# A mixture-of-experts kernel on one core: a drain, the base of a tile list, and the order of stores

**Profile.** The page is one execution under the profiler, slowest core; times in us unless marked ns, Lnnn a source line. Parts: engine busy times, 40 slices in busy tenths (PEclk is TensorE's granted clock), DMA queues, the critical chain, the costliest instruction groups (busy, mean ns, idle before and its releaser), DMA issues.

```text
span 235.7 us, 4056 instructions
## 1 busy us (share of the span) xinstructions
PE 203.8 (86%) x1259; PEld 175.3 (74%) x1259; DVE 166.6 (71%) x558; ACT 143.4 (61%) x259; POOL 166.9 (71%) x180
## 2 busy tenths in 40 slices
PE   7999999998898684699999999999999999798200
PEld 3899999997797463588878888888978889686100
DVE  1269999998766883359999999997587666455520
ACT  3768978875556745246776666776569764554200
POOL 5437777877777777745766877787777778777730
PEclk9999999999999999599999999999999999999955
DMA  5899793532278811997849777657897589978970
GB/s 172 248 319 285 233 286 95 136 118 85 87 272 278 318 60 34 332 343 271 330 161 356 268 271 254 255 185 250 298 375 266 217 279 332 394 236 253 313 255 0
DMA packets 25799, 56.11 MB, mean 238 GB/s; under 512 B 4872, under 2 KB 11280, under 8 KB 23218
## 3 DMA queue, kind: packets, MB, share of 16 engines
q1 hardware_dynamic: 20800, 47.27, 58.6%
q0 software_dynamic: 4544, 8.54, 10.4%
q10 hardware_dynamic: 434, 0.06, 0.2%
HBM read 22.76 MB, written 13.02 MB: 152 GB/s over the span
## 4 chain that ended last, share of the span: by engine, by line
POOL 35%; DVE 20%; issue 19%; PE 15%; DMA 6%; SPq 1%; POOLq 0%; DVEq 0%
POOL results L527 25%; POOL slots L519 10%; PE dd L983 5%; PE hp L966 3%; DVE hs L854 2%; DVE ffn L841 2%; DMA results<-rows,back_row 2%; DMA z<-results 2%; PE hp L969 2%; PE hp L1010 1%; DVE top_exp L692 1%; DMA picked<-slots 1%; PE misc L1043 1%; DVE rows L867 1%; DMA slots<-y_rows,slot 1%
## 5 line engine op out<-in xcount | busy, mean ns | idle before, releaser
L527 POOL DMA_INDIRECT results<-rows,back_row x78 | 94.1, 1206 | 31.1 <-issue 23.7
L519 POOL DMA_INDIRECT slots<-y_rows,slot x64 | 66.9, 1045 | 25.7 <-issue 18.9
L1033 PE MATMUL hp<-xs,w 128*128 128x512 f32 x192 | 50.5, 398 | 1.6 <-DVE xs L848 1.6
L854 DVE TENSOR_TENSOR hs<-hs_raw,hs 128x1024 fp32r<-128x1024 f32 x36 | 43.9, 1221 | 10.0 <-ACT hs L596 9.8
L588 ACT ACTIVATE hs_raw<-hp 128x1024 f32<-128x1024 f32 x32 | 32.8, 1025 | 29.3 <-PE hp L1033 29.3
L1033 PEld LDWEIGHTS hp<-xs,w 128*128 128x128 f32 x192 | 36.2, 191 | 9.9 <-issue 2.0
L596 ACT ACTIVATE hs<-hs_raw 128x1024 fp32r<-128x1024 f32 x36 | 38.2, 1061 | 0.6
L983 PE MATMUL dd<-cond,hs_raw 128*128 128x128 f32 x256 | 35.5, 282 | 0.0
L983 PEld LDWEIGHTS dd<-cond,hs_raw 128*128 128x128 f32 x256 | 31.6, 192 | 0.3 <-issue 0.2
L545 ACT ACTIVATE hs_raw<-hp,fc_bias 128x256 f32<-128x256 f32 x64 | 26.0, 468 | 4.1 <-PE hp L969 2.2
L1043 PE MATMUL misc<-hs,w 128*128 128x512 f32 x96 | 27.4, 423 | 0.0
(11 more groups left out here) (154 smaller groups left out, 294.2 us busy)
## 6 DMA issues: line engine op xcount, KB each, us to landing
w<-ffn SPq DMA_DIRECT2D x20, 1024.0 KB, 5.3
picked<-slots SPq DMA_DIRECT2D x16, 264.0 KB, 3.2
ffn_raw<-in_wT SPq DMA_DIRECT2D x8, 512.0 KB, 5.8
z<-results SPq DMA_DIRECT2D x8, 512.0 KB, 4.9
cond<-in_cexpT SPq DMA_DIRECT2D x32, 80.0 KB, 2.4
x_rows<-in_x SPq DMA_DIRECT2D x1, 2048.0 KB, 11.7
out<-z SPq DMA_DIRECT2D x8, 256.0 KB, 4.6
xs_raw<-in_xT SPq DMA_DIRECT2D x7, 256.0 KB, 5.1
```

Of the source, the lines that this page charges most:

```text
L519: pool.indirect_dma_start(out=slots, out_offset=bass.IndirectOffsetOnAxis(ap=slot[:, p, n:n + 1], axis=0), in_=y_rows[:, p % YB, k, r, :], ...
L527: pool.indirect_dma_start(out=results, out_offset=bass.IndirectOffsetOnAxis(ap=back_row[:, t, r:r + 1], axis=0), in_=rows[:, t % RB, r, :] ...
L854: dve.tensor_tensor(hs[:, u, 1, g, :], hs_raw[:, u, 1, g, :], hs[:, u, 0, g, :].bitcast(F32), ALU.subtract).then_inc(c_lo, 1)
L1033: mm = pe.matmul(hp[:, g, n * TILE:(n + 1) * TILE], w[:, t % WB, 0, part, f * P:(f + 1) * P], xs[:, (NP + t) % XB, v, :], start=m == 0, st ...
```

**Old kernel.**

- time, median of 3 runs: 238.14 us (237.66 to 239.77)
- profiled execution, its time: 237.69 us
- its span: 235.7 us
- mean granted clock of TensorE: 0.961
- busy in the span: PE 203.8 us, DVE 166.6, ACT 143.4, POOL 166.9

**Task.**

```python
h = gelu(einsum('bnd,hd->bnh', x, fc1_w) + fc1_b)            # x: 32 x 128 x 128
shared = einsum('bnh,sh->bns', h, fc2_w) + fc2_b             # 96 columns
We, be = experts_w[indices], experts_b[indices]              # one of 16 per sequence
y = concatenate([shared, einsum('bnh,bph->bnp', h, We) + be[:, None, :]], -1)

top_v, top_i = top_k(y.reshape(-1, 128) @ router_w.T, 2)     # 4096 tokens, 8 experts
routing_w = softmax(top_v, -1)
for e in range(8):
    w_e = sum(where(top_i == e, routing_w, 0.0), -1)
    out = out + gelu(xf @ expert_w1[e].T) @ expert_w2[e].T * w_e[:, None]
return x + out
```

**Modification.** The block is opened with `no_gpsimd_drain=True`. List 1 holds tiles 3 to 5 instead of 3 to 6 and rests on pieces 0 to 12 (26 sequences); tile 6 goes to the third list, which now has ten wide tiles. Both early lists are made within the loop over the pieces, ahead of `choose` and `mark`. On PE `rank(LAST)` moves behind the first tile's whole upper layer, on DVE `place_pairs(LAST)` moves behind the first `tile_low`. SP reads the end counts and issues the fillers among tiles 3 to 5 instead of 4 to 6. The stores of chunks 0 to 3 are issued singly behind loads 4 to 7.

```diff
-LIST_PIECE = (LAST - 6, LAST - 2, LAST)
-LIST_WIDE = (3, 4, 9)
+LIST_PIECE = (LAST - 6, LAST - 3, LAST)
+LIST_WIDE = (3, 3, 10)
...
-        block_ctx = ctx.enter_context(nc.Block())
+        block_ctx = ctx.enter_context(nc.Block(no_gpsimd_drain=True))
...
-                    if t == 4:
+                    if t == LIST_START[1]:
                         sp.wait_ge(s_end, 1)
                         sp.sem_inc(s_go, 1)
                         ends_at = registers(end_i[0:1, :], 0, (EXP - 1) * ROOM * UNIT + TOKENS)
-                    if 4 <= t <= 6:
-                        for e in range((t - 4) * 3, min((t - 3) * 3, EXP)):
+                    if n == 1:
+                        for e in range((t - LIST_START[1]) * 3, min((t - LIST_START[1] + 1) * 3, EXP)):
                             write_filler(ends_at[e], e)
...
-            for c in range(CHUNKS - 1):
+            for c in range(CHUNKS):
                 load_chunk(c)
-            for c in range(CHUNKS // 2):
-                store_chunk(c)
-            load_chunk(CHUNKS - 1)
+                if c >= CHUNKS // 2:
+                    store_chunk(c - CHUNKS // 2)
             for c in range(CHUNKS // 2, CHUNKS):
                 store_chunk(c)
...
+                for i in (0, 1):
+                    if p == LIST_PIECE[i] + 2:
+                        early_counts(i)
+                    if p == LIST_PIECE[i] + 3:
+                        early_list(i)
                 if p:
                     choose(p - 1)
                     mark(p - 1)
-                if p == LIST_PIECE[0] + 2:
-                    early_counts(0)
-                if p == LIST_PIECE[0] + 3:
-                    early_list(0)
...
             mark(LAST)
-            early_counts(1)
+            picked_low(1)
+            tile_low(0, 0)
             place_pairs(LAST)
             dve.tensor_copy(end_i[:, :], run[:, NP, :]).then_inc(s_end, 1)
-            picked_low(1)
-            early_list(1)
-            tile_low(0, 0)
             tile_low(0, 1)
...
             tile_up(0, 0)
-            rank(LAST)
             turn_in(1)
             tile_up(0, 1)
+            rank(LAST)
             weights_of(1)
```

**Estimate beforehand.** POOL was taken as the bound, with PE's stall at tile 3 and POOL's drain at the end. From 237.69 us, 6.0 (PE and POOL), 5.1 (drain) and 0.3 (stores), 11.4 in sum, gave 226.3, range 223.6 to 231.4.

**Outcome.** New time over old: 0.9597, so faster.

The changed kernel takes 229.14 us, the median of four executions (228.74 to 229.55), against 238.83 us (237.66 to 239.77) of the kernel before: a ratio of 0.9597 (95% interval 0.9543 to 0.965). The forecast was 226.3 with a range of 223.6 to 231.4: the sign and the range hold, and 2.9 us of the forecast gain are missing. The profiled execution took 229.17 us with a span of 227.2; what follows compares it with the profiled execution before (237.69, span 235.7).

What follows compares the result with a forecast made beforehand.

Steps and rivals of the forecast that it cites:

- The drain: Block's end: without POOL's drain the span ends just behind SP's arrival, 5.1 us less (bounds 0 and 5.1).
- The stall at tile 3: PE waits 5.44 us for tile 3's rows and loses 2.25 to the slow clock; list 1 brings tile 3 5.55 earlier.
- I take 6.0 for both: PE and POOL then move together: Second stage: PE and POOL both come 6.0 us earlier, and later tiles, chunk loads and SP's end with them.
- with its scatters as long as they were: Bound on POOL's end: at most 6.4 us earlier, 2.37 from its first scatter and 4.0 from two other waits.
- POOL hardly ever waits: Reading of the waits: POOL works through from first spread to last scatter, its scatters waiting only 7.3 us for DVE's rows.
- POOL is held more often: Rival, 2%: DVE's tile_low holds one more scatter per wide tile, 0.91 each, 14.6 us in all, giving 240.9.
- New waits eat the stall's gain: Rival, 15%: fillers and tile 4's weights cost 2 to 4 us there or at pick 6, giving 228.5 to 230.5.
- The stores: Stores 0 to 3 spread out between loads 4 to 7 at the end: 0.3 us gained.
- the best case: Stores: the scatter that releases load 7 lands in 2.3 us instead of 5.32, and 3.0 us are gained.
- the worst case: Stores: store 3 travels with load 7 and adds half of its 4.23 us, 2.1.
- The base: Forecast counted from the profiled execution's 237.69; the runs' median, 0.45 above, was left out as inside their spread.

Runs made afterwards that it cites:

- old_rank: The changed kernel with rank(LAST) and place_pairs(LAST) back where they stood before: 228.27 us, ratio 0.955.
- split_low: The changed kernel with each tile_low subtraction of 1024 columns done as four of 256 columns: 226.65 us, ratio 0.9497.
- ring_of_four: The changed kernel with four buffers of rows in place of three: 227.36 us, ratio 0.9505.
- before_split_ring: The kernel before, with tile_low in quarters and four buffers of rows: 237.66 us, ratio 0.9956.
- bound_only: The changed kernel with only a bounds check added to SP's load of its 24 counts: 228.58 us, ratio 0.958.
- drain_back: The changed kernel with POOL's closing drain put back: 236.09 us, ratio 0.9901.
- list_only: The kernel before with the list change alone (list 1 of three tiles, 26 sequences, made amid the pieces): 233.12 us, ratio 0.9771.
- old_stores: The changed kernel with the old end order (loads 0 to 6, stores 0 to 3, load 7, stores 4 to 7): 229.67 us, ratio 0.9611.
- drain_only: The kernel before without POOL's drain, nothing else changed: 233.82 us, ratio 0.9776.

**Why the prediction was right, and where it was wrong.**

**The drain** (5.1): right. Alone it measured 5.3. Its value is no constant, though: the drain ends 9.06 us behind the end of POOL's last scatter, and what it costs is that less the time by which SP comes behind the same end. With SP's 3.95 that was 5.1; with the changed kernel's 2.1 it is 7.0 by this rule, and 7.5 was measured.

**The stall at tile 3**: right in each part. Its `turn_in` came 5.48 us earlier, the clock was kept, the eight fillers moved without a new stall (PE waited 1.31 us at tile 3 and 0.63 at tile 6), and the list work amid the pieces was covered. Alone, the list change measured 5.5 us.

**"I take 6.0 for both: PE and POOL then move together"**: this is the step that failed. PE moved by 6 to 7 us, POOL's last scatter by 1.6. The sentence before had it that POOL could end at most 6.4 earlier "with its scatters as long as they were". Set against that bound, the trace after gives 4.8 us to three terms, of which I had priced none:

- the first scatter at 103.30, not 101.64: 1.66, from spreads held in `tile_low`, which now runs beside them;
- the 77 scatters ahead of the last one 1.6 longer in sum (94.7 in place of 93.1), held likewise;
- 1.5 more in the gaps between them (25.9 in place of 28.4 less 4.0), which the waits for ACT's rows behind the late landing account for.

6.4 - 4.8 is the 1.6 seen. The end behind POOL returned 1.84 where I had 0.3, so 4.4 short of 6.0 became 2.9 short in all. That return was not foreseen: part of POOL's lateness falls behind the scatters that SP's last load waits for (see the stores), so the time came inside the range in part by luck.

The runs say how these terms act. An execution without the first (old_rank) is not faster by more than the noise, taking away the second (split_low) gives 1.9 us, the third (ring_of_four) 1.2, the last two together 2.7 (2.0, 1.8 and 3.5 by the ratios; of these only the 2.7 is clear of the noise). The reason lies in the reading I began with. "POOL hardly ever waits" made me call POOL the bound; before_split_ring shows that in the kernel before the rows set the pace of the wide tiles (PE's `turn_in` still come 6.4 us apart there, at 125.56, 132.00 and 138.41) and POOL, with its holds, just kept it: freed of 12 us of holds it waited 17.7 us longer for rows and ended no earlier. The change moved PE ahead by 7 us and so used POOL's slack up. From then on POOL was behind, its lag let PE run up against the ring of three, and the lead was lost there. The ring could have been priced: the waits of the kernel before have it, 5.3 us in sum, and the forecast has no term for it. An engine that rarely waits may be the bound, or may be one that is fed at just its own rate; the view of waits can't tell these apart.

**The rivals.** "POOL is held more often" had the right mechanism and the wrong price: the long scatters are as many as before (26 against 28 over 1.2 us), and the place that decides is POOL's slack, not the count. "New waits eat the stall's gain" named the fillers and the weights; the waits that came are elsewhere, at ACT's rows.

**The stores** (0.3): the sum is right to the measurement, 0.7 us with an uncertainty larger than that, but it hides two larger terms that I had as the best and worst case. SP's end behind POOL is 2.0 to 2.1 us in the four profiled kernels with the new order, three buffers and the old `tile_low` (the changed kernel, bound_only, old_rank, drain_back) and 4.3 to 4.4 in the two with the new list and the old order (list_only, old_stores). POOL ends between 223.99 and 224.84 in the four, and at 222.36 and 223.27 in the two. ACT's longest wait for a landed scatter is 4.4 to 4.9 us in the four and 3.1 and 3.2 in the two, and with the old list it was 2.7 (the kernel before) and 3.2 (drain_only):

```profile
ACT rows L609 <- DMA results<-rows,back_row: 6.9, 3, 4.4
```

```profile
ACT rows L611 <- DMA results<-rows,back_row: 4.8, 3, 3.1
```

```profile
ACT rows L609 <- DMA results<-rows,back_row: 5.3, 3, 2.7
```

(the changed kernel, then list_only, then the kernel before: us in total, times, longest). That the early store makes tile 17's last scatter land late is what these rows suggest: it took 6.19 us in the changed kernel against 5.6 in list_only and 5.5 in old_stores. No run moved that one store alone, so it is not shown.

Both cases can be read from SP's queue. SP's end is that of the last store, which can go out only behind load 7 and its sums. In the changed kernel load 7 is

```profile
216.64 0.64 SPq L444 DMA_DIRECT2D z<-results  x1
```

and lands 6.63 us later; before, it went out at 222.50 and landed in 4.23. So it goes out 5.86 us earlier, but lands only 3.46 earlier. POOL's scatter that released it before, the last of tile 19, moved from 217.12 to 213.56, 3.56 us and not 6.0; in the new order it had landed within 3.1 us of its start in place of 5.32 (the best case), and the load took 2.40 longer (the worst case). The two cancel. On the path that ended the kernel the missing 2.9 us are therefore 2.4 of POOL's lag at that scatter and 0.4 of stores, and POOL's waits at 216 and 222 lie behind it.

**The base**: I started from the profiled execution's 237.69 and left the median there. The medians of before, with more executions, are 238.5 to 239.2. From 238.83 the same gain would have given 227.4, so by the medians 1.7 us of gain are missing and 1.1 are the base; the account above, from trace to trace, is the one of 2.9.

**Open**: drain and list alone gain 10.8 in sum, together with the moved rank 9.3 (old_stores). Each figure is uncertain by about 1.2, so the overlap may be nothing.

**What to carry to other kernels.**

A gain on one engine reaches the end only as far as the slack of the engine behind it: before passing it on, work out how long that engine needs without any wait, from its first to its last instruction at today's durations, and compare. A buffer ring that waits for DMAs to land is a limit on how far one engine may run ahead; it may stand in the waits before the change as a small row (here 5.3 us), and a forecast that moves that engine ahead has to price it. And where a closing drain hides the last microseconds, edits at the end must be timed without it.

**What the runs showed of the hardware.**

POOL's drain at the end of the block began ahead of its last scatter's end and lasted 10.88 to 13.52 us, but in all four kernels profiled with it (before, list_only, drain_back, before_split_ring) it ended 9.05 to 9.07 us behind the end of that scatter. The longest of them:

```profile
L112 POOLq DRAIN  x1: 13520/13520/13520, 222.5 to 222.5; - x1
```

Last, a scatter issued at 208.34 took 6.19 us to land while the DMA engines were busy for a share of only 0.15 in 212 to 214 us. What it waited for there the trace does not show.
